# Expert layer of a transformer block: relu outputs of even and odd tiles in two buffers

### What does this kernel compute?

```python
x = x + attention(layernorm(x), adj, adj, Wq, bq, Wk, bk, Wv, bv)
logits = xf @ router_w                      # xf = layernorm(x), 1354 x 256
gate_vals, idx = top_k(logits, 2); gates = softmax(gate_vals)
for e in range(8):                          # w1[e] 256x1024, w2[e] 1024x256
    h = relu(xf @ w1[e] + b1[e]) @ w2[e] + b2[e]
    y = layernorm(xf + h) * gamma[e] + beta[e]
    out += w_e[:, None] * y                 # w_e: the gate of expert e, or 0
x = x + out
```

### What does the change do?

The tile `hT_sb` becomes a pair: even tiles use `hT_even` in the old place, odd tiles `hT_odd`, placed behind `y_out`. ScalarE's wait ahead of the relu of tile i now asks for both halves of `h_lo` of tile i - 2 in place of tile i - 1, and tile 1 has no such wait. The order of instructions on every engine stays.

```diff
-        hT_sb, h_hi_even, h_hi_odd, h_lo_even, h_lo_odd = chain("v_hi", [
-            ("hT_sb", [P, F], F32), ("h_hi_even", [P, FC, P], F32R), ("h_hi_odd", [P, FC, P], F32R),
+        hT_even, h_hi_even, h_hi_odd, h_lo_even, h_lo_odd = chain("v_hi", [
+            ("hT_even", [P, F], F32), ("h_hi_even", [P, FC, P], F32R), ("h_hi_odd", [P, FC, P], F32R),
...
-            ("y_sum", [P, D], F32), ("y_mid", [P, D], F32), ("y_out", [P, 2, D], F32)])
-        assert start_of["y_out end"] <= start_of["pT_lo end"]
+            ("y_sum", [P, D], F32), ("y_mid", [P, D], F32), ("y_out", [P, 2, D], F32),
+            ("hT_odd", [P, F], F32)])
+        assert start_of["hT_odd end"] <= start_of["pT_lo end"]
+        hT = (hT_even, hT_odd)
...
             def split_h(i, u, b):                     # VectorE
-                dve.tensor_tensor(h_lo[u][:].rearrange("p c n -> p (c n)")[:, at], hT_sb[:, at],
+                dve.tensor_tensor(h_lo[u][:].rearrange("p c n -> p (c n)")[:, at], hT[u][:, at],
...
             def take_h(i, u, b, e):                   # ScalarE
-                    m = act.activation(hT_sb[:, c * P:(c + 1) * P], psum[:, 2 * u + b, f * P:(f + 1) * P],
+                    m = act.activation(hT[u][:, c * P:(c + 1) * P], psum[:, 2 * u + b, f * P:(f + 1) * P],
...
             def split_h(i, u, b):                     # ScalarE
-                act.activation(h_hi[u][:].rearrange("p c n -> p (c n)")[:, at], hT_sb[:, at], ACT.Copy)\
+                act.activation(h_hi[u][:].rearrange("p c n -> p (c n)")[:, at], hT[u][:, at], ACT.Copy)\
...
             def step(i, u, first=False, last=False):  # ScalarE
-                if not (first and i == 0):
-                    act.wait_ge(h_ready, HB * i)
+                if not first:
+                    act.wait_ge(h_ready, HB * (i - 1))
                 take_h(i, u, 0, e)
                 split_h(i, u, 0)
                 if first and i == 1:
                     take_xT(i + 1)
                     exp_gap(T - 1)
                 take_h(i, u, 1, e)
```

More of the change, by code:

```diff
@@ L210, in block_kernel @@
         assert start_of["w2_lo_even end"] <= start_of["v_hi"]
-        hT_sb, h_hi_even, h_hi_odd, h_lo_even, h_lo_odd = chain("v_hi", [
-            ("hT_sb", [P, F], F32), ("h_hi_even", [P, FC, P], F32R), ("h_hi_odd", [P, FC, P], F32R),
+        hT_even, h_hi_even, h_hi_odd, h_lo_even, h_lo_odd = chain("v_hi", [
+            ("hT_even", [P, F], F32), ("h_hi_even", [P, FC, P], F32R), ("h_hi_odd", [P, FC, P], F32R),
             ("h_lo_even", [P, FC, P], F32R), ("h_lo_odd", [P, FC, P], F32R)])
         assert start_of["h_lo_odd end"] <= start_of["adj_sb"]
-        w2_hi_odd, w2_lo_odd, y_sum, y_mid, y_out = chain("adj_sb", [
+        w2_hi_odd, w2_lo_odd, y_sum, y_mid, y_out, hT_odd = chain("adj_sb", [
             ("w2_hi_odd", [P, FC, D], F32R), ("w2_lo_odd", [P, FC, D], F32R),
-            ("y_sum", [P, D], F32), ("y_mid", [P, D], F32), ("y_out", [P, 2, D], F32)])
-        assert start_of["y_out end"] <= start_of["pT_lo end"]
+            ("y_sum", [P, D], F32), ("y_mid", [P, D], F32), ("y_out", [P, 2, D], F32),
+            ("hT_odd", [P, F], F32)])
+        assert start_of["hT_odd end"] <= start_of["pT_lo end"]
+        hT = (hT_even, hT_odd)
         h_hi, h_lo = (h_hi_even, h_hi_odd), (h_lo_even, h_lo_odd)
```

### What does the profiler show before the change?

The page is one execution under the profiler, slowest core; times in us unless marked ns, Lnnn a source line. Parts: engine busy times, 40 slices in busy tenths (PEclk is TensorE's granted clock), DMA queues, the critical chain, the costliest instruction groups (busy, mean ns, idle before and its releaser), DMA issues. The chain is left out here.

```text
span 368.7 us, 9030 instructions
## 1 busy us (share of the span) xinstructions
PE 335.7 (91%) x2558; PEld 315.3 (85%) x2558; DVE 288.2 (78%) x905; ACT 223.6 (61%) x529; POOL 221.0 (60%) x305
## 2 busy tenths in 40 slices
PE   7999899999999989968799999999999999999750
PEld 3889799999999779867799999999999999999650
DVE  4664578888889878785888888988988988888950
ACT  4573544444443366855588688688787778878600
POOL 2183103222222348669897787787888888876751
PEclk9899999999999999999999999999999999999965
DMA  8999944333332164865557557656656756755121
GB/s 258 329 349 349 422 176 134 119 118 120 120 121 73 41 212 112 250 140 160 163 151 231 163 153 244 172 150 228 181 155 208 202 156 190 220 159 142 17 29 14
DMA packets 31811, 63.88 MB, mean 173 GB/s; under 512 B 3566, under 2 KB 21948, under 8 KB 31660
## 3 DMA queue, kind: packets, MB, share of 16 engines
q1 hardware_dynamic: 24300, 54.90, 45.5%
q0 software_dynamic: 6416, 7.66, 10.8%
q10 hardware_dynamic: 1072, 1.05, 0.9%
HBM read 55.72 MB, written 7.88 MB: 173 GB/s over the span
## 5 line engine op out<-in xcount | busy, mean ns | idle before, releaser
L664 PE MATMUL psum<-xT_slot,w_now 128*128 128x128 f32 x928 | 110.8, 278 | 4.2 <-ACT xT_slot L1256 2.1
L664 PEld LDWEIGHTS psum<-xT_slot,w_now 128*128 128x128 f32 x928 | 105.8, 192 | 9.0 <-issue 5.5
L1265 ACT ACTIVATE hT_sb<-psum,b1T 128x128 f32<-128x128 f32 x232 | 65.7, 365 | 47.2 <-PE psum L664 20.3
L1357 POOL TENSOR_TENSOR rstd<-var,minus_half 128x1 f32<-128x1 f32 x40 | 54.8, 1370 | 19.6 <-DVE var L889 13.7
L1365 POOL DMA_INDIRECT slots<-ent,slot_i x22 | 23.9, 1084 | 53.2 <-DVE ent L930 42.6
L1401 POOL DMA_INDIRECT out<-y_out,row_now x29 | 48.9, 1686 | 6.5 <-issue 6.2
L1389 POOL TENSOR_TENSOR xb_slot<-x_slot,norm_sb 128x256 f32 (+1 forms) x29 | 45.6, 1572 | 3.0 <-PE psum L642 3.0
L673 PE MATMUL psum<-w_hi_even,h_hi_even 128*128 128x256 f32 x120 | 36.3, 302 | 5.6 <-DVE h_lo_even L1053 5.6
L1044 DVE TENSOR_TENSOR w_lo_even<-w_sb,w_hi_even 128x1024 fp32r<-128x1024 f32 x30 | 36.5, 1219 | 0.8 <-issue 0.8
L1044 DVE TENSOR_TENSOR w_lo_odd<-w_sb,w_hi_odd 128x1024 fp32r<-128x1024 f32 x28 | 35.9, 1284 | 0.7 <-issue 0.7
L1032 DVE SCALAR_TENSOR_TENSOR y_mid<-y_mid,rstd,norm_sb 128x256 f32<-128x256 f32 x29 | 21.3, 735 | 19.1 <-POOL rstd L1357 19.1
(11 more groups left out here) (187 smaller groups left out, 834.8 us busy)
## 6 DMA issues: line engine op xcount, KB each, us to landing
w_now<-w SPq DMA_DIRECT2D x29, 1024.0 KB, 5.1
w_sb<-w SPq DMA_DIRECT2D x8, 1024.0 KB, 11.7
adj_sb<-adj SPq DMA_DIRECT2D x10, 677.0 KB, 4.1
norm_sb<-norm_rows SPq DMA_DIRECT2D x1, 3072.0 KB, 16.6
out<-x_res SPq DMA_DIRECT2D x11, 128.0 KB
xf_rows<-xf_now SPq DMA_DIRECT2D x11, 128.0 KB
xf_early<-xf_now SPq DMA_DIRECT2D x7, 128.0 KB, 1.8
x_res<-x SPq DMA_DIRECT2D x3, 256.0 KB, 5.3
```

The source lines that it names most:

```text
L664: m = pe.matmul(psum[:, 2 * u + b, f * P:(f + 1) * P], w1_now[:, u, c, at:at + P], xT_slot[:, u, c, :], start=(c == 0), stop=(c == DC - 1))
L1265: m = act.activation(hT_sb[:, c * P:(c + 1) * P], psum[:, 2 * u + b, f * P:(f + 1) * P], ACT.Relu, bias=bias[:, c:c + 1])
L1357: pool.tensor_tensor(rstd2[:], var2[:], minus_half[:, 0:1], ALU.pow).then_inc(done, 1)
```

### What were the times without the change?

| what | value |
|---|---|
| time, median of 3 runs | 368.03 us (367.95 to 371.01) |
| the profiled execution's own time | 370.51 us |
| its span | 368.7 us |
| TensorE busy | 335.7 us (91%) |
| VectorE busy | 288.2 us (78%) |
| ScalarE busy | 223.6 us (61%) |
| GpSimd busy | 221.0 us (60%) |
| chain that ended last, DMA `out<-y_out,row_now` | 37% of the span |

### Did it help?

Change in run time: -0.47%.

| what | before | after |
|---|---|---|
| time, median of 22 runs each | 368.70 us (366.69 to 372.30) | 366.76 us (366.29 to 368.50) |
| ratio, after to before | | 0.9953, 95% interval 0.9932 to 0.9975 |
| the profiled execution's own time | 370.51 us | 366.67 us |
| its span | 368.7 us | 364.9 us |
| interval between row additions, mean of 20 steady ones | 7.04 us | 7.04 us |

The kernel is 0.47% faster, 1.7 us of 368.7 (0.9 to 2.5 us by the interval).

A forecast was written before the change was run, and what follows sets the result against it. The prediction took the chain of row additions, each waiting for the last to land, to bound the steady tiles. Only tile 1 gained: 368.0 - 0.9 = 367.1 us, range 364.0 to 368.9.

The forecast's parts named there:

- the wait at tile 1: ScalarE idles 2.71 us for h_lo_even at tile 1; removing this wait was to gain 0.9 us, the whole forecast gain.
- the exponential of the gap: At tile 1, ready at 149.65 but run at 150.66; was to start near 149.75, moving the second relu half 0.9 us.
- the steady waits: ScalarE's waits for h_lo in the steady expert tiles, 12.5 us in 10 waits; removing them was to gain nothing.
- this end: The last tile's end: a chain of VectorE work with no wait for ScalarE, so no gain there.
- the beat: Period of row additions in the steady expert tiles: expected 7.05 us as before, since no step of it waits for ScalarE.
- the 7.04 us: Steady tiles' period, forecast as 7.05 us: each row addition waits for the last's landing, 6.51 us flight, then hold and issue.
- The strongest rival: Earlier w1 loads collide with row additions: 0.2 us more flight in some 21 links, 371.3 us; slower by over 1%: 0.11.

### Why was the prediction right, and which step of it failed?

The prediction said 367.1 us from 368.0, a gain of 0.9 us made at tile 1 alone, with nothing from the 12.5 us of ScalarE's waits in the steady tiles. Measured were 366.76 us against 368.70, a ratio of 0.9953 (0.9932 to 0.9975). That the 367.1 us came within 0.4 us of the measured time is in part luck: they start from a median of three runs that lies 0.7 us below the 368.70 us of 22, and the gain, 1.7 us by the ratio, was taken too small by about as much.

**The main cause of the gain: the wait at tile 1, 0.95 us.** Before, ScalarE did not start the relu of tile 1 until VectorE had both halves of `h_lo` of tile 0, and the exponential of the gap, which stands behind it in ScalarE's order, ran about 1.0 us after its input was ready. VectorE then had to wait for the second half of `h_hi` of tile 1, on its way to the list of units and the first moments. The prediction put this at 0.9 us; the trace shows 0.95 us (from the gap to the second `h_lo_odd` 3.14 us before, 2.19 us after). It is 3.14 to 3.16 us in all four profiled kernels that keep the wait, and 2.19 us in both that lack it. With only the wait at tile 1 removed the kernel took 367.40 us, 0.9975 of before (0.9955 to 0.9995), that is 0.92 us; with every other wait removed but this one kept it took 368.84 us, 0.9999 (0.9972 to 1.0027). The prediction also saw that the exponential, not the relu, holds the second half back: VectorE still waits 0.93 us there after the change.

**The rest of the 1.7 us is not settled.** Its interval reaches down to 0.9 us, so nothing more than tile 1 is needed. In the traces two more pieces, which the prediction put at nothing, go with the steady waits. At tile 0, from the last `x_res` of attention to the second `h_lo_even`, it was 6.15 to 6.17 us in the four kernels that keep these waits and 5.62 and 5.64 us in the two that lack them. Between tile 1 and the third row addition it was 30.47 us before and 30.43 with the old steady waits, 30.18 and 30.16 without them. With tile 1 that is 1.78 us of the kernel after (0.54, 0.95 and 0.29). But with the steady waits alone removed, where the trace has 0.8 us of this, the timed runs show nothing (0.9999, with an interval that reaches to a gain of 1.0 us). How a wait that starts with tile 2 acts on tile 0 was not found.

The clock is a rival for part of the gain that no run excludes. Twelve of 22 executions of the kernel after had a mean granted clock of 0.980 or more, against three of 23 before, and among those alone the medians differ by 0.2 us (366.57 and 366.76 us). The gap between the two profiled spans, 3.8 us, is for its larger part in two stretches that go with TensorE's clock: 1.25 us in attention, with 0.72 against 1.00 from 12 to 18 us, where the kernels are the same, and 0.82 us at the end, where 24 matmuls took 5.46 us against 4.60 us. The prediction had called this end a chain of VectorE work; the 24 matmuls stand in that chain too.

**Right: the steady waits do not set the beat.** Ahead of the relu ScalarE waited 12.5 us for VectorE before; after the change it waits 14.1 and 13.3 us for TensorE ahead of the copies of w2, and row additions come 7.04 us apart in both kernels. The wait moved to the next thing that ScalarE needs.

**Wrong: what sets the 7.04 us.** The prediction said that each row addition waits for the landing of the last, and that 6.51 us of flight, hold and issue make the beat. The runs refute this step. After the change the flight is 6.0 us, and GpSimd no longer waits for it, yet the beat is 7.04 us to the hundredth. In both kernels the issue of the row addition stands at the same distance from VectorE's work: 0.27 to 0.30 us behind the end of its second `h_lo` in 18 of 20 steady tiles before, and in all 21 after. And with half of `w2_lo` left out of the kernel before, 1.1 us less work on VectorE in each tile, the beat fell to 6.70 us (second half) and 6.63 us (first half), where TensorE is busy all the time. The flight fell as well in these two, to 6.0 and 3.8 us, so it is the kernel after, with 6.0 us and 7.04 us, that tells the two apart. What sets it is VectorE: it works through y, the two halves of `w2_lo` and the two of `h_lo`, and waits for a root of GpSimd that itself ends only 0.42 us after the op that VectorE runs beside it. Before, the landing of the row addition came 0.4 us or so after GpSimd was ready to wait for it and 0.26 us ahead of the end of VectorE's `h_lo` (288.09 and 288.35 us). A chain of waits that is followed back from the end goes to the wait, and so it named the landing at every tile, though another cycle of the same length went on beside it.

That the root's end hangs on what VectorE runs beside it is seen in its duration: 1.87 us beside the 1024 columns, 1.16 us beside 16 columns. With the second half of `w2_lo` left out, where the root started later against the first half, it took 1.4 and 1.7 us by turns from the fifth such tile on, and ended 0.42 to 0.44 us behind it all the same. The Trainium skill, "SBUF — State Buffer", section "Who interferes with whom", says that a VectorE instruction with two SBUF inputs contends with a GpSimd instruction that reads SBUF, because its second input comes through an interface that the two share. The subtraction of `w2_lo` has two SBUF inputs and the root reads SBUF, and the trace agrees in the steady tiles: the root ended 0.42 us behind the subtraction. It does not hold whenever the two overlap: at tile 26 of the kernel before, the root took 0.82 us and was over 0.70 us ahead of the end of a subtraction that had started 0.30 us behind it.

```profile
345.95 0.82 POOL L1357 TENSOR_TENSOR rstd<-var,minus_half 128x1 f32<-128x1 f32 x1 [0.41 <-DVE var L1023]
346.25 1.22 DVE L1044 TENSOR_TENSOR w_lo_even<-w_sb,w_hi_even 128x1024 fp32r<-128x1024 f32 x1
```

There GpSimd had stood idle ahead of the root; in the steady tiles the root's record begins while that of the issue ahead of it still runs (286.72 against 285.64 + 1.62 = 287.26 us), so its real start may be later than recorded. No run took these apart.

**The strongest rival came with the other sign.** It said that TensorE, freed a little earlier, would start the load of w1 sooner and lengthen the flight of the row additions by 0.2 us; the prediction added that the flight could as well get shorter. The load did start sooner, 0.3 us behind the issue of the row addition in place of 0.7 to 0.8 us. The flight went down, from 6.5 to 6.0 us, in both kernels without the steady waits (6.0 and 6.1 us), and stayed at 6.6 us in the one that kept them. As the flight does not set the beat, the shorter one gained nothing. What a longer one would have cost no run shows; the landing was close enough to VectorE's cycle that it could have cost something.

### What carries over to other kernels?

A buffer that ends a long wait of an engine off the critical cycle moves that wait to its next input; what such a change is worth is found in the start and the end of the stage, where an order of instructions (here an exponential behind a relu) ties two chains together. Look first how far back a chain of waits reaches before its shares are compared between kernels. When it names one thing at every tile, look for a second cycle of the same length before believing it: a wait of 0.4 us ahead of a step is not proof that the step sets the beat, and the test is to shorten one of the two. Before a difference of half a per cent is put down to a wait, compare the granted clock of the executions. Do not count work as hidden behind another engine's operation before its duration has been compared with and without that work.

### What did the runs show of the hardware that was not expected?

- GpSimd's root of 128 values took 1.87 us beside VectorE's subtraction of 1024 columns, 1.16 us beside 16 columns, and 0.81 us at the last two tiles of the kernel before, with only an operation of 256 columns (0.48 us) beside it.
- GpSimd's gather of rows has no wait for `y_out` in the code, and yet its issue started 0.20 us behind the end of VectorE's `y_out` (283.22 against 282.67 + 0.35 = 283.02 us after, 286.21 against 286.00 us before), with 0.35 us of idle time ahead of it. No run here took `y_out` away, so the cause is only suggested.
- One descriptor issue of GpSimd at tile 0 took 2.05 or 2.06 us in the four profiled kernels that keep the steady waits, and 1.00 us in the two that lack them. It starts 1.18 or 1.19 us after VectorE starts its pair of `w_lo_even` subtractions in the four, and 1.17 us after it in the two, about when the second subtraction of the pair begins. GpSimd's work behind it then comes later, and VectorE's next subtraction took 2.11 us before and 1.60 us after. This is the 0.54 us at tile 0; that 0.01 us decides who goes first would fit, but was not tried.
- TensorE's granted clock fell to 0.50 behind a wait of 5.82 us for gathered rows, in the kernel with the second half of `w2_lo` left out: 24 matmuls of 256 columns took 5.2 us, and 3.1 us at 1.00 in the kernel before.
